# A graph layer with residual and layer norm on eight cores: the loads read contiguous blocks of DRAM

## The chip, the cores and the metric

The kernel runs on all 8 cores of one Trainium2 chip as one program. No core talks to another. Each core has TensorE (PE, matmul), VectorE (DVE), ScalarE (ACT), GpSimd (POOL) and SyncE (SP), which here only issues DMAs. The metric is the device time of the slowest core, in microseconds. The kernel before took 107.59 us, the median of 3 runs (107.04 to 108.42).

## The reference

```python
HW = jnp.einsum('bnf,fo->bno', x, W)            # B, N, F = 8, 2048, 128
A_norm = relu((adj + adj.T) * 0.5)              # adj is 2048 x 2048, fp32
D = jnp.sum(A_norm, axis=1)
d = jnp.where(D > 0, D ** -0.5, 0.0)
L = eye(N) - d[:, None] * A_norm * d[None, :]
out = relu(jnp.einsum('nm,bmo->bno', L, HW))
y = layernorm(x + out, axis=-1)                 # eps 1e-5
```

## The kernel before

The 2048 nodes are 16 tiles of 128. Each core owns four row tiles (512 rows) and four of the eight batches. It numbers the tiles so that its own come first (T = 16, OWN = 4) and computes the product of its 512 rows with all 2048 nodes. For the degrees it needs the whole symmetric sum A + A^T, so every core reads the whole of `adj`, once, 17.8 MB, and its half of `x`, 4.2 MB.

**Shells.** `adj` is read in 16 shells. Shell k holds the tiles of row k from column k on and those of column k from row k on, 2(T - k) tiles of 128 x 128 fp32 (64 KB each); the host has transposed the column ones. The shells of the own rows (k < 4) come as two loads, a near part (8, 6, 4, 2 tiles, the columns of own tiles) and a far part (24 tiles). Shells 4 to 15 are one load each, of 24, 22, ... 2 tiles. That is 272 tiles in 20 loads. The shells go into a ring of 88 tiles in SBUF (`shells`), so a load may have to wait until an earlier shell has been worked off: shell 2 for shell 0, shells 3 and 4 for shell 1, shell 5 for shell 2, and so on. `x` comes in 16 loads X[m] of 256 KB, one for each node tile, each after a shell. Each of these loads has 128 pieces, one for each SBUF partition.

SP issues all of them in one order (lines 211 to 236): near part, far part, X, next shell. The only waits in it are those for room in the ring, on `far_added` and `far_added_pool` for own shells and on `v_ready` for later ones.

**The work of an own shell k (0 to 3).** DVE adds near tiles (`near_sums`, line 428), splits the row in a high and low part for the product (`row_lo`, line 408), copies transposed tiles (line 444), and then waits for the far part and adds two groups of four far tiles (`own_sums`, line 436), while POOL adds the third (line 288). PE transposes the sums, ACT takes the relu and row sums out of PSUM, DVE adds up the degree, POOL takes its power of -1/2 (line 257). ACT and DVE scale and split X (lines 321 and 414).

**The work of a later shell k (4 to 15).** DVE adds the two halves of the shell in place (`far_sums`, line 449), ACT takes the relu and the row sum (line 364), DVE adds the row into a column accumulator V (line 479), from which PE takes column sums (line 576). PE runs the product of node tile k - 1 (line 583, three passes of high and low parts) as soon as DVE has written `xl` of that tile.

**The end.** After the last product PE multiplies by W, ACT scales, DVE and POOL do the layer norm, and SP stores the output.

Of the kernel before, what the change touches and what calls it, by code (L numbers as in the profile page):

```python
# [25 lines left out]
P = 128  # L26
# [15 lines left out]
def shell_parts(k, T, OWN):  # L42


    if k >= OWN:
        return [[(k, j, False) for j in range(k, T)] + [(j, k, True) for j in range(k, T)]]
    near = [(k, j, False) for j in range(k, OWN)] + [(j, k, True) for j in range(k, OWN)]
    return [near, [(j, k, False) for j in range(OWN, T)] + [(k, j, True) for j in range(OWN, T)]]
# [17 lines left out]


def gnn_resnorm(nc, x, adj, W, out):
    _, T, NB, F = x.shape
    OWN = out.shape[2]  # L70
    NOWN = OWN * P
    FAR = T - OWN
# [5 lines left out]
    with ExitStack() as ctx:  # L78
        def sb(name, shape, dt=F32):
            return ctx.enter_context(nc.sbuf_tensor(name, shape, dt))  # L80

        def sem(name):
            return ctx.enter_context(nc.semaphore(name))

        shells = sb("shells", [P, RING_TILES * P])
# [4 lines left out]
        X = sb("X", [P, T, NB, F])  # L90
# [59 lines left out]
        x_in = [sem(f"x{k}_in") for k in range(T)]  # L150
# [60 lines left out]
        @block.sync  # L211
        def _(sp):

            x_after = [[] for k in range(T)]
            for m in range(T):
                x_after[m if m < X_PROMPT else m + 1 if m < X_LATE else T - 1].append(m)
            at = 0
            for k in range(T):
                if frees[k] is not None:
                    old = frees[k]  # L220
                    if old < OWN:

                        sp.wait_ge(far_added, (FB - 1) * (old + 1))
                        sp.wait_ge(far_added_pool, old + 1)
                    elif old < T - 2:

                        sp.wait_ge(v_ready, old - OWN + 1)
                start = places[k]
                for part, s in zip(shell_parts(k, T, OWN), shell_in[k]):
                    sp.dma_start(shells[:, start * P:(start + len(part)) * P], adj[:, at * P:(at + len(part)) * P])\  # L230
                      .then_inc(s, 16)
                    start += len(part)
                    at += len(part)
                for m in x_after[k]:
                    sp.dma_start(X[:, m], x[:, m]).then_inc(x_in[m], 16)
            sp.dma_start(Wsb[:, :], W).then_inc(w_in, 16)
            for u, (b, t0, t1) in enumerate(units):
                sp.wait_ge(out_ready[u], 1)
                sp.dma_start(out[b, :, t0:t1], res[:, b, t0:t1]).then_inc(stored, 16)
            sp.wait_ge(stored, 16 * len(units))  # L240
# [435 lines left out]
```

## Time and profile before

| | |
|---|---|
| median of 3 runs | 107.59 us |
| the profiled execution | 107.58 us |
| its span, on the slowest core (core 5) | 105.8 us |
| spans of all cores | 102.4 to 105.8 us |
| PE busy | 70.1 us (66%) |
| DVE busy | 69.7 us (66%) |
| ACT busy | 54.7 us (52%) |
| POOL busy | 41.7 us (39%) |
| DMA, share of 16 engines' span on SP's queue | 70.8% |
| HBM read | 22.09 MB |

The table is of core 5. Busy shares are averages over the span: a DMA share of 70.8% is made of a long stretch in which the DMA engines are busy all the time and one in which no load is left. A DMA engine counts as busy while a packet of its own is under way, also while that packet waits for memory; so the share says whether work was queued, and GB/s says how fast it moved.

### The profile page before, as it was taken

The numbers are of one execution on the slowest core, as the hardware profiler recorded it, in microseconds if no ns is written. First come the engines' busy times: TensorE is split into PE (matmuls) and PEld (weight loads), VectorE is DVE, ScalarE is ACT, GpSimd is POOL, SyncE is SP. The second block draws the span as 40 slices with busy tenths as digits, with TensorE's granted clock in tenths as the row PEclk, the third lists the DMA queues.
The fourth block names the chain that finished last, engine by engine and source line by source line (L and its number), as shares of the span: only waits on it lengthen the run. The fifth ranks groups of instructions, "written<-read, shape, count | busy, mean of one in ns | idle before, by whom it ended". The sixth has DMA issues, their size and how long they took to land. (4 is left out here: it accounts for less than half of the span.)

```text
span 105.8 us, 1194 instructions; the slowest of 8 cores (102.4 to 105.8 us)
## 1 busy us (share of the span) xinstructions
PE 70.1 (66%) x348; PEld 57.5 (54%) x348; DVE 69.7 (66%) x143; ACT 54.7 (52%) x135; POOL 41.7 (39%) x50
## 2 busy tenths in 40 slices
PE   0003174179985279749977798999799999996000
PEld 0001162168864177637654676788588888895000
DVE  0006473684961655499897999999888541099980
ACT  4002037337383049174573945876656532678970
POOL 7000362853954645833415055224322230017760
PEclk9999999999999955795999999999999999999975
DMA  2999999998989999998899999999910000000045
GB/s 39 266 209 253 315 348 276 311 366 259 273 261 312 301 323 300 288 326 217 299 244 315 319 326 278 318 290 323 346 70 0 0 0 0 6 0 0 19 180 198
DMA packets 6054, 23.21 MB, mean 219 GB/s; under 512 B 672, under 2 KB 1312, under 8 KB 4896
## 3 DMA queue, kind: packets, MB, share of 16 engines
q1 hardware_dynamic: 6048, 23.14, 70.8%
q8 instruction: 3, 0.05, 0.2%
q14 instruction: 3, 0.02, 0.1%
HBM read 22.09 MB, written 1.05 MB: 219 GB/s over the span
## 5 line engine op out<-in xcount | busy, mean ns | idle before, releaser
L583 PE MATMUL psum<-S_hi,xh 128*128 128x512 f32 (+1 forms) x80 | 32.0, 400 | 4.3 <-DVE xl L414 4.0
L257 POOL TENSOR_TENSOR d<-degree,mhalf 128x1 f32<-128x1 f32 x16 | 16.1, 1006 | 37.3 <-DVE degree L469 25.7
L583 PE MATMUL psum<-S_lo,xh 128*128 128x512 f32 (+1 forms) x80 | 29.6, 370 | 0.0
L583 PE MATMUL psum<-S_hi,xl 128*128 128x512 f32 (+1 forms) x80 | 29.4, 368 | 0.0
L583 PEld LDWEIGHTS psum<-S_hi,xh 128*128 128x128 f32 x80 | 16.3, 204 | 7.7 <-DVE xl L414 5.7
L553 PE MATMUL psum<-ident,far_sum 128*128 128x128 f32 x48 | 10.5, 380 | 12.1 <-DVE far_sum L436 12.1
L321 ACT ACTIVATE xh<-X,d 128x512 fp32r<-128x512 f32 x16 | 11.5, 722 | 13.1 <-issue 8.1
L583 PEld LDWEIGHTS psum<-S_lo,xh 128*128 128x128 f32 x80 | 16.4, 205 | 2.0
L583 PEld LDWEIGHTS psum<-S_hi,xl 128*128 128x128 f32 x80 | 16.2, 202 | 2.4
L553 PEld LDWEIGHTS psum<-ident,far_sum 128*128 128x128 f32 x48 | 7.9, 195 | 14.4 <-DVE far_sum L436 14.2
L350 ACT ACTIVATE psum<-psum 128x512 f32<-128x512 f32 x12 | 7.0, 583 | 14.8 <-PE psum L553 14.8
L414 DVE SCALAR_TENSOR_TENSOR xl<-X,d,xh 128x512 fp32r<-128x512 f32 x16 | 13.0, 814 | 2.1 <-ACT xh L321 2.1
L364 ACT ACTIVATE shells<-shells 128x1536 f32<-128x1536 f32 (+11 forms) x12 | 10.8, 896 | 4.8 <-DVE shells L449 4.8
L436 DVE TENSOR_TENSOR far_sum<-shells 128x512 f32<-128x512 f32 x8 | 8.6, 1122 | 6.0 <-DMA shells<-in_adj 6.0
L449 DVE TENSOR_TENSOR shells<-shells 128x1536 f32<-128x1536 f32 (+11 forms) x12 | 12.2, 1017 | 0.0
L288 POOL TENSOR_TENSOR far_sum<-shells 128x512 f32<-128x512 f32 x4 | 7.0, 1741 | 12.0 <-DMA shells<-in_adj 12.0
L479 DVE TENSOR_TENSOR V<-V,shells 128x1408 f32<-128x1408 f32 (+10 forms) x11 | 10.4, 949 | 0.0
L303 POOL TENSOR_TENSOR rstd<-vareps,mhalf 128x4 f32<-128x4 f32 (+1 forms) x5 | 5.4, 1074 | 10.0 <-DVE vareps L529 10.0
L408 DVE SCALAR_TENSOR_TENSOR S_lo<-far_sum,S_hi 128x512 fp32r<-128x512 f32 x12 | 8.2, 684 | 0.3 <-ACT S_hi L331 0.3
L553 PE MATMUL psum<-ident,own_sum 128*128 128x128 f32 x6 | 1.9, 424 | 8.7 <-DVE own_sum L428 8.7
L331 ACT ACTIVATE S_hi<-far_sum 128x512 fp32r<-128x512 f32 x12 | 7.4, 617 | 0.0
L428 DVE TENSOR_TENSOR own_sum<-shells 128x512 f32<-128x512 f32 (+3 forms) x4 | 2.0, 504 | 7.8 <-DMA shells<-in_adj 7.8
(43 smaller groups left out, 76.3 us busy)
## 6 DMA issues: line engine op xcount, KB each, us to landing
shells<-in_adj SPq DMA_DIRECT2D x5, 1536.0 KB, 12.6
X<-in_x SPq DMA_DIRECT2D x16, 256.0 KB, 11.6
shells<-in_adj SPq DMA_DIRECT2D x1, 1408.0 KB, 18.2
shells<-in_adj SPq DMA_DIRECT2D x1, 1280.0 KB, 13.3
shells<-in_adj SPq DMA_DIRECT2D x1, 1152.0 KB, 8.4
shells<-in_adj SPq DMA_DIRECT2D x2, 512.0 KB, 8.8
shells<-in_adj SPq DMA_DIRECT2D x1, 1024.0 KB, 11.7
shells<-in_adj SPq DMA_DIRECT2D x1, 896.0 KB, 10.5
```

The source lines that it names most:

```text
L257: pool.tensor_tensor(d[:, k:k + 1], degree[:, k:k + 1], mhalf[:, 0:1], ALU.pow).then_inc(d_ready, 1)
L288: pool.tensor_tensor(far_sum[:, i:i + GT, cols(k)], by_tile(tiles(k, j, k, False, GT)), by_tile(tiles(k, k, j, True, GT)), ALU.add).then_i ...
L321: act.activation(xh[:, k % XRING], X[:, k].rearrange("p b f -> p (b f)"), ACT.Copy, scale=d[:, k:k + 1]).then_inc(xh_ready, 1)
L331: act.activation(S_hi[:, k], own_sum[:, k] if k < OWN else far_sum[:, k - OWN], ACT.Relu, accum_out=row_part[:, k, 0:1]).then_inc(hi_done, 1)
L364: act.activation(far_row(k), far_row(k), ACT.Relu, accum_out=row_part[:, k, 1:2])\
L408: dve.scalar_tensor_tensor(out=S_lo[:, k], in0=own_sum[:, k] if k < OWN else far_sum[:, k - OWN], scalar=0.0, in1=S_hi32[:, k], op0=ALU.ma ...
L414: dve.scalar_tensor_tensor(out=xl[:, k % XRING], in0=X[:, k].rearrange("p b f -> p (b f)"), scalar=d[:, k:k + 1], in1=xh32[:, k % XRING], ...
L436: dve.tensor_tensor(far_sum[:, i * GT:(i + 1) * GT, cols(k)], by_tile(tiles(k, j, k, False, GT)), by_tile(tiles(k, k, j, True, GT)), ALU.a ...
L449: dve.tensor_tensor(far_row(k), far_row(k), tiles(k, k, k, True, T - k), ALU.add).then_inc(row_added, 1)
L479: dve.tensor_tensor(beyond, beyond, tiles(k, k, k + 1, False, T - k - 1), ALU.add)\
L553: last = pe.transpose(in_psum(name)[:, cols(i)], source, ident[:, :])
L583: last = pe.matmul(Y[u], xs[:, m % XRING, b * F:(b + 1) * F], S[:, m, t0 * P:t1 * P], start=(m == 0 and i == 0), stop=(m == T - 1 and i == 2))
```

## The change

The arrays in DRAM are laid out in another way by the host, and the loads read them accordingly. Before, the packed `adj` is one matrix of 128 rows; a row has 272 x 128 fp32 (139,264 bytes), and a load of n tiles takes 512n bytes out of each of the 128 rows, at a distance of 139,264 bytes. After, each load's 128 pieces stand one behind the other in DRAM: the pieces are as long as before (512n bytes) and their distance is their own length, so one load reads one block of 64n KB. For `x`, the pieces are 2,048 bytes; their distance was 32,768 bytes and is now 2,048. The places in SBUF, the number of loads, their order and waits, and all that the engines compute are as they were.

```diff
-    _, T, NB, F = x.shape
+    T, _, NB, F = x.shape
...
                 for part, s in zip(shell_parts(k, T, OWN), shell_in[k]):
-                    sp.dma_start(shells[:, start * P:(start + len(part)) * P], adj[:, at * P:(at + len(part)) * P])\
-                      .then_inc(s, 16)
+                    block_of = adj[at * P * P:(at + len(part)) * P * P].rearrange("(p c) -> p c", p=P)
+                    sp.dma_start(shells[:, start * P:(start + len(part)) * P], block_of).then_inc(s, 16)
                     start += len(part)
                     at += len(part)
                 for m in x_after[k]:
-                    sp.dma_start(X[:, m], x[:, m]).then_inc(x_in[m], 16)
+                    sp.dma_start(X[:, m], x[m]).then_inc(x_in[m], 16)
...
             packed[rows] = np.concatenate(
-                [adj_tiles[order[i], :, order[j], :].T if transposed else adj_tiles[order[i], :, order[j], :]
-                 for k in range(T) for part in shell_parts(k, T, OWN) for i, j, transposed in part], axis=1)
+                [np.concatenate([adj_tiles[order[i], :, order[j], :].T if transposed else adj_tiles[order[i], :, order[j], :]
+                                 for i, j, transposed in part], axis=1).reshape(-1)
+                 for k in range(T) for part in shell_parts(k, T, OWN)])
...
-            "in_x": np.ascontiguousarray(x_tiles[group * NB:(group + 1) * NB][:, order].transpose(2, 1, 0, 3)),
+            "in_x": np.ascontiguousarray(x_tiles[group * NB:(group + 1) * NB][:, order].transpose(1, 2, 0, 3)),
```

## Rows read from the trace of the kernel before

**Rows 1.** Spans and granted TensorE clock of cores 4 and 5, a pair on die 1.
```profile
core 4: 103.9 us, clock 0.953
core 5: 105.8 us, clock 0.933
```

**Rows 2.** The page's 40 slices of 2.645 us: DMA busy tenths, GB/s, packets.
```profile
DMA  2999999998989999998899999999910000000045
GB/s 39 266 209 253 315 348 276 311 366 259 273 261 312 301 323 300 288 326 217 299 244 315 319 326 278 318 290 323 346 70 0 0 0 0 6 0 0 19 180 198
DMA packets 6054, 23.21 MB, mean 219 GB/s; under 512 B 672, under 2 KB 1312, under 8 KB 4896
```

**Rows 3.** Waits of all engines for loads: us in total, times, longest.
```profile
POOL far_sum L288 <- DMA shells<-in_adj: 12.0, 3, 9.5
DVE own_sum L428 <- DMA shells<-in_adj: 7.8, 1, 7.8
DVE far_sum L436 <- DMA shells<-in_adj: 6.0, 3, 3.3
```

**Rows 4.** DVE in order of time: start, us, [idle before <-releaser].
```profile
12.16 2.37 DVE L436 TENSOR_TENSOR far_sum<-shells 128x512 f32<-128x512 f32 x2 [1.70 <-DMA shells<-in_adj]
...
19.94 2.37 DVE L436 TENSOR_TENSOR far_sum<-shells 128x512 f32<-128x512 f32 x2 [0.99 <-DMA shells<-in_adj]
...
26.51 1.55 DVE L436 TENSOR_TENSOR far_sum<-shells 128x512 f32<-128x512 f32 x2
...
35.35 2.36 DVE L436 TENSOR_TENSOR far_sum<-shells 128x512 f32<-128x512 f32 x2 [3.27 <-DMA shells<-in_adj]
...
41.72 1.75 DVE L449 TENSOR_TENSOR shells<-shells 128x1536 f32<-128x1536 f32 x1
...
48.04 1.62 DVE L449 TENSOR_TENSOR shells<-shells 128x1408 f32<-128x1408 f32 x1
```

**Rows 5.** Issues of shells 2, 3, 4 and 5 on SP in order of time.
```profile
14.56 0.80 SPq L230 DMA_DIRECT2D shells<-in_adj  x2
...
22.33 0.80 SPq L230 DMA_DIRECT2D shells<-in_adj  x2
...
23.70 0.37 SPq L230 DMA_DIRECT2D shells<-in_adj  x1
...
29.27 0.33 SPq L230 DMA_DIRECT2D shells<-in_adj  x1
```

**Rows 6.** Issue to landing (KB, us): shells 4 and 5, the first near part, X.
```profile
shells<-in_adj SPq DMA_DIRECT2D x1, 1536.0 KB, 17.6
...
shells<-in_adj SPq DMA_DIRECT2D x1, 1408.0 KB, 18.2
...
shells<-in_adj SPq DMA_DIRECT2D x1, 512.0 KB, 7.0
...
X<-in_x SPq DMA_DIRECT2D x16, 256.0 KB, 11.6
```

**Rows 7.** Core 5 by stretches; the last two columns are DMA share and GB/s.
```profile
2.20:12.00 9.80, 0.87 (x3) 0.50 (x3) 1.85 (x3) 0.93 (x3) 0.55 (x1) 1.00 0.96 244
12.00:16.00 4.00, 2.53 (x11) 2.13 (x12) 2.92 (x3) 0.95 (x3) 2.64 (x2) 1.00 1.07 363
16.00:36.00 20.00, 12.65 (x60) 10.17 (x58) 11.44 (x23) 9.98 (x28) 11.42 (x14) 1.00 0.95 293
36.00:74.00 38.00, 31.85 (x144) 25.42 (x145) 33.34 (x46) 22.74 (x50) 15.93 (x13) 0.87 0.95 297
```

**Rows 8.** Core 4 in the second of these stretches.
```profile
12.00:16.00 4.00, 2.58 (x11) 2.19 (x12) 2.93 (x3) 1.01 (x3) 2.64 (x2) 1.00 1.01 383
```

**Rows 9.** The chain that ended last: its start, and the last links before stores.
```profile
72.08 0.74 DVE shells L449
72.82 0.60 DVE S_lo L408
73.42 0.64 DVE xl L414
...
75.48 2.87 PE psum L583 x15
...
84.72 5.62 PE psum L583 x27
```

## The prediction

> **What bounds the kernel now.** I read the cores first: core 5 is the slowest by span, and core 4 beside it is 1.9 us shorter [rows 1]. All work below is done on core 5, in one execution of 107.58 us, whose span is 105.8 us; the 1.8 us between them lie around the span, and the median of the runs, 107.59 us, is the same time, so a saving in the span is taken off 107.6 us.
>
> Second, the slices. From the second to the 29th slice, 2.6 to 77 us, the DMA engines are busy for eight or nine tenths or more, and then the loads are over [rows 2]. So the loads are never short of issued work in that time, and still they move only 209 to 366 GB/s. The stretches say it more coarsely: 244 GB/s from 2.2 to 12 us, 363 from 12 to 16, 293 from 16 to 36, 297 from 36 to 74, all at a DMA share of 0.95 to 1.07 [rows 7]. An engine that is busy at 244 GB/s and at 363 GB/s alike spends part of its busy time waiting for memory. That is the quantity which a new layout in DRAM can change, in either direction.
>
> Third, who waits for the loads. DVE waits 7.8 us for the first near part and 6.0 us, in three waits, for far parts; POOL waits 12.0 us beside it [rows 3]. In order of time the DVE waits are 1.70 us before the far part of shell 0 (at 12.16), 0.99 us before shell 1 (at 19.94), none before shell 2 (at 26.51), and 3.27 us before shell 3 (at 35.35) [rows 4]. From shell 4 on DVE shows no wait for a load. But that is closer than it looks: shell 4 is issued at 23.70 and lands 17.6 us later, at 41.3, and DVE takes it at 41.72; shell 5 is issued at 29.27, lands 18.2 us later at 47.5, and is taken at 48.04 [rows 4 to 6]. The margins are 0.4 and 0.6 us.
>
> Fourth, the chain of waits. Its end is work of DVE (shells, S_lo, xl), then of PE (the product, nearly without gaps from 75.5 us on), then the tail [rows 9]. No DMA stands there, because the chain has no load left to wait for after 77 us. What the loads set is when DVE gets to shell 4. From there on the work is DVE's and PE's own, and it moves as one block: what DVE gains at 35.35 us, it has gained at the end.
>
> So the kernel is paced by the loads up to 35.35 us, and by DVE and PE behind it, with the loads only half a microsecond ahead.
>
> **The change, part by part.** The instructions are the same in number, order and shape on all engines, SP's included: 20 loads of shells and 16 of X, with the same waits. No cost of issue is added. The pieces are as long as before, so the number of packets should stay at 6054, of which 672 are the small ones under 512 B [rows 2], and so should the 23.21 MB. The host's packing is not in the time. What is left is one term: the rate at which the same packets are served. Its size is not in the trace of before, so I bound it.
>
> *Above:* the best stretch of several microseconds in this kernel is 12 to 16 us, 363 GB/s on core 5 and 383 GB/s on core 4 at the same time [rows 7, 8]. Two neighbouring cores loading at once have thus been served at over 360 GB/s each, with the old layout. I take 363 as the upper end. *Below:* I take 276 GB/s, 7% under today's 297; the nearest row is again a stretch of this kernel, 244 GB/s in the first 10 us, when all cores start on the same shell in step [rows 7]. That row is a worst case in which start-up is included, so I go about a third of the way to it.
>
> *The value I take* is 330 GB/s, the middle between the 293 to 297 GB/s of most of the run and 363. The reason to expect a rise at all is the spread of the rates at full busy share: something other than the DMA engines makes packets wait, and pieces 136 KiB apart (X: 32 KiB) spread the pieces of one load over a far larger area of the memory than one block of 1.5 MB does. I choose the middle since nothing in the trace says how much of the waiting comes from where the pieces lie.
>
> From 297 to 330 GB/s a byte takes 10% less time. The loads start to move in the first slice, so I count from 2.65 us.
> - Far part of shell 0: (12.16 - 2.65) x 0.10 = 0.95 us earlier. DVE waited 1.70 us there, so all of it is gained.
> - Far part of shell 1: (19.94 - 2.65) x 0.10 = 1.7 us earlier. DVE is ready 0.95 us earlier and had 0.99 us of wait, 1.94 together: 1.7 us is gained.
> - Shell 2 is not waited for. Shell 3 is issued when shell 1 has been added, at 22.33, and shell 2 still is in the queue then (issued at 14.56, taken at 26.51) [rows 4, 5]. With both moved by about 1.7 us the queue does not run empty, and the rate goes on counting.
> - Shell 3: (35.35 - 2.65) x 0.10 = 3.3 us earlier. DVE is ready 1.7 us earlier and had 3.27 us of wait: 3.3 us is gained, and 1.7 us of the wait stays.
> - Shells 4 and 5: (41.3 - 2.65) x 0.10 = 3.9 and (47.5 - 2.65) x 0.10 = 4.5 us earlier, more than the 3.3 us by which DVE wants them earlier. The same holds for all later ones. What DVE shows behind it is late next: nothing; it runs from one addition into the next.
> - X: 16 loads of 256 KB, 11.6 us from issue to landing [rows 6], queued behind shells. They move with the shells and are waited for by ACT only; I cost them at nothing of their own. Were they to come at the old pace, they would still come with the shell ahead of them, as now.
>
> Sum: 107.6 - 3.3 = **104.3 us**.
>
> At the upper end, 363 GB/s, a byte takes 18% less: shell 3 could land 5.9 us earlier. DVE can use 1.7 (shell 0) + 0.99 + 3.27 = 6.0 us, so 5.9 us is gained: 101.7 us. That is also about all there is, since the waits of rows 3 are then used up but for the first.
>
> The Trainium skill (DMA: Bandwidth & Descriptors, Latency and other measured facts) reports that pieces at a pitch of 512 KiB ran at 207 GB/s per direction and at a padded pitch at 214, and that only pitches of 2 MiB and more cost much. Our 136 KiB is far under that; by this rule the layout is worth 0 to 3%, 0 to 1 us, and the time would be about 107. The same skill (HBM Reference, Specifications (TRN2)) puts a core's share of the memory that two cores have in common at about 358 GB/s, which agrees with 363 and 383 GB/s being the best stretch of the two cores here.
>
> **The rivals.**
>
> *1. The layout makes no difference (0.33).* Packets wait because two cores and 32 engines ask one memory for more than it gives, wherever the pieces lie. For it: X pieces of 2 KB at 32 KiB and shell pieces of 12 KB at 136 KiB share the queue, and no slice, whatever its mix, stands out; the rate of 12 to 16 us was reached with the old layout. Against it: the rate at full busy share differs by half between neighbouring stretches, which a plain limit does not do. The DVE waits stay at 1.70, 0.99 and 3.27 us: 107.6 us. The Trainium skill has this as a rule (Perfetto Trace Analysis, Contiguity and DMAs): contiguity matters only within the line of one SBUF partition, and that is what does not change here. I give it a third.
>
> *2. The new layout is slower (0.15).* The 16 DMA engines work at 16 groups of partitions in step. Their pieces now lie a few pieces apart, 4 to 48 KiB, where they lay hundreds of KiB apart; in step, they ask the same part of the memory at the same time. The place is the same as above, the wait for shell 3. For it: the slowest long stretch is the first, 244 GB/s, when all cores and engines are in step, and the first near part of 512 KB took 7.0 us from issue to landing [rows 6, 7]. At 276 GB/s a byte takes 7.6% more: 32.7 x 0.076 = 2.5 us later at shell 3, and the shells behind it, 0.4 to 0.6 us ahead of DVE today, then arrive too late by (41.3 - 2.65) x 0.076 - 2.5 - 0.4 = 0.0 and (47.5 - 2.65) x 0.076 - 2.5 - 0.6 = 0.3 us. That gives 107.6 + 2.8 = 110.4 us. It decides for slower by 2% from about 280 GB/s, 6% under today.
>
> **How the numbers follow.** The loads getting faster has 0.52, no difference 0.33, slower 0.15. The predicted time is that of the first, 104.3 us, with a range of its own of 101.7 to 106.6. Two per cent is 2.15 us, about what a measurement of this kernel can tell from no change: faster by more than that means under 105.4 us, a rate of 318 GB/s or more. Of the first case I put 0.45 below 105.4 and 0.07 above it; of the second 0.31 within 2% and 0.01 on each side, for the noise of the start; of the third 0.12 above 109.7 and 0.03 within. That makes 0.46 faster, 0.41 within, 0.13 slower. The range over all cases is 101.5 to 109.0: it leaves out most of the third case (0.13) and a few hundredths below, where more than the waits for loads would have to vanish.
>
> **What would show it.** The GB/s row between 2.6 and 74 us is at about 330 and its end, the slice with 70 GB/s, comes one to three slices earlier. Packets and MB stay as they are; if the packets were not 6054, the loads would not have been cut as I assume. DVE's waits before the far parts fall to about 0.8, 0.2 and 1.7 us, and its first addition of shell 4 starts at 38.4 instead of 41.72. From there to the end of the span it takes as long as now, 64.1 us. If the rate rises and the end does not move, then something between shell 3 and shell 4 is in the way (the transposes, ACT's relu, POOL), or DVE's work beside faster DMA writes takes longer. If the GB/s row is the same, rival 1 holds, and if the first slices are under 240 GB/s, rival 2.

## The result, and the profile after

The changed kernel takes 103.92 us (median of 4 runs, 103.56 to 104.20); beside it, on the same chip, the kernel before took 107.31 us. The ratio is 0.970, with a 95% interval of 0.964 to 0.976. The forecast was 104.3 us. The sum behind it is right in its total and wrong in how it is made up, which the experiments show. Medians here and below are over all executions, but a ratio and its interval leave out executions in which the cores of one die ran slower at a lower clock, so a ratio need not be the quotient of the two medians.

The page of the kernel after, of its slowest core (now core 1): the span, the rows of DMA, and the packets.

```profile
span 102.1 us, 1194 instructions; the slowest of 8 cores (100.6 to 102.1 us)
...
DMA  1989999999999999999999999999700000000145
GB/s 40 276 226 277 277 324 282 286 380 260 371 285 304 309 303 313 359 335 309 306 332 342 277 365 339 326 300 305 246 24 0 0 0 0 6 0 0 51 155 206
DMA packets 6054, 23.21 MB, mean 227 GB/s; under 512 B 672, under 2 KB 1312, under 8 KB 4896
```

The packets and megabytes are those of [rows 2]. The last slice with loads is the 30th as before, but a slice is now 2.55 us: the last load lands at 75.5 us on this core, where it landed at 78.8 us on core 5 before. The spread of the cores' spans has shrunk from 3.4 us to 1.5.

DVE of the same core in order of time, the places of [rows 4]:

```profile
12.21 2.37 DVE L436 TENSOR_TENSOR far_sum<-shells 128x512 f32<-128x512 f32 x2 [4.42 <-DMA shells<-in_adj]
...
19.77 2.37 DVE L436 TENSOR_TENSOR far_sum<-shells 128x512 f32<-128x512 f32 x2 [0.78 <-DMA shells<-in_adj]
...
26.35 1.55 DVE L436 TENSOR_TENSOR far_sum<-shells 128x512 f32<-128x512 f32 x2
...
32.05 1.56 DVE L436 TENSOR_TENSOR far_sum<-shells 128x512 f32<-128x512 f32 x2 [0.24 <-DMA shells<-in_adj]
...
38.04 1.76 DVE L449 TENSOR_TENSOR shells<-shells 128x1536 f32<-128x1536 f32 x1 [0.53 <-DMA shells<-in_adj]
...
44.24 1.63 DVE L449 TENSOR_TENSOR shells<-shells 128x1408 f32<-128x1408 f32 x1 [0.47 <-DMA shells<-in_adj]
```

The far part of shell 3 is taken at 32.05 us where it was taken at 35.35, 3.3 us earlier. From there to the end of the span it is 70.05 us, before it was 70.45. So 3.3 of the 3.7 us by which the span is shorter were gained by shell 3, and the other 0.4 between shells 3 and 4; from shell 4 on it is 64.1 us in both. Two small waits are new, 0.53 us at shell 4 and 0.47 at shell 5, where DVE had none before.

The stretches of the same core (last two columns: DMA share, GB/s), beside [rows 7]:

```profile
2.20:12.00 9.80, 0.87 (x3) 0.50 (x3) 1.85 (x3) 0.93 (x3) 0.55 (x1) 1.00 0.96 252
12.00:16.00 4.00, 2.48 (x11) 2.08 (x12) 2.93 (x3) 0.91 (x3) 2.64 (x2) 1.00 1.06 322
16.00:36.00 20.00, 14.09 (x73) 11.09 (x72) 14.31 (x25) 12.12 (x34) 13.60 (x15) 1.00 0.98 310
36.00:74.00 38.00, 30.43 (x148) 24.11 (x147) 34.16 (x49) 23.45 (x52) 15.25 (x13) 0.96 0.97 318
```

The long stretches went from 293 to 310 GB/s and from 297 to 318; the busy share rose a little too, from 0.95 to 0.98 and 0.97, so not all of that is served faster per busy engine. As a mean over the eight cores it was 297 before and 311 after from 16 to 36 us. That is 5 to 7%, not the 11% of the forecast. Over the whole way to shell 3, from 2.65 to 35 us, the mean over the cores rose only from 293 to 301 GB/s, 2.7%. And yet the time came out as forecast.

### The profile page after: what moved, and what is told of

Read it like the earlier page. It is cut to its first block and busy times, and to the rows that moved or that the text cites. A ratio compares the mean times of both kernels' runs of the same rounds, so it can differ in the third digit from the quotient of the medians.

```text
span 102.1 us, 1194 instructions; the slowest of 8 cores (100.6 to 102.1 us)
## 1 busy us (share of the span) xinstructions
PE 67.1 (66%) x348; PEld 54.6 (53%) x348; DVE 70.2 (69%) x143; ACT 54.9 (54%) x135; POOL 41.7 (41%) x50
## 2 busy tenths in 40 slices
DMA packets 6054, 23.21 MB, mean 227 GB/s; under 512 B 672, under 2 KB 1312, under 8 KB 4896
## 5 line engine op out<-in xcount | busy, mean ns | idle before, releaser
L583 PE MATMUL psum<-S_hi,xh 128*128 128x512 f32 (+1 forms) x80 | 30.9, 386 | 6.3 <-DVE xl L414 5.8
L583 PE MATMUL psum<-S_lo,xh 128*128 128x512 f32 (+1 forms) x80 | 28.3, 354 | 0.0
L583 PE MATMUL psum<-S_hi,xl 128*128 128x512 f32 (+1 forms) x80 | 28.3, 354 | 0.0
L583 PEld LDWEIGHTS psum<-S_hi,xh 128*128 128x128 f32 x80 | 15.5, 194 | 9.9 <-DVE xl L414 8.2
L583 PEld LDWEIGHTS psum<-S_hi,xl 128*128 128x128 f32 x80 | 15.4, 192 | 2.2
L414 DVE SCALAR_TENSOR_TENSOR xl<-X,d,xh 128x512 fp32r<-128x512 f32 x16 | 14.0, 875 | 2.1 <-ACT xh L321 2.1
L553 PEld LDWEIGHTS psum<-ident,far_sum 128*128 128x128 f32 x48 | 7.1, 181 | 14.6 <-DVE far_sum L436 13.1
L436 DVE TENSOR_TENSOR far_sum<-shells 128x512 f32<-128x512 f32 x8 | 7.8, 1022 | 5.4 <-DMA shells<-in_adj 5.4
L517 DVE TENSOR_TENSOR far_sum<-far_sum,X 128x512 f32<-128x512 f32 (+1 forms) x5 | 2.9, 581 | 4.6 <-ACT far_sum L382 4.6
L576 PEld LDWEIGHTS psum<-ones,V 128*128 128x128 f32 x22 | 3.9, 202 | 3.8 <-issue 3.3
```

The source lines that it names most:

```text
L414: dve.scalar_tensor_tensor(out=xl[:, k % XRING], in0=X[:, k].rearrange("p b f -> p (b f)"), scalar=d[:, k:k + 1], in1=xh32[:, k % XRING], ...
L436: dve.tensor_tensor(far_sum[:, i * GT:(i + 1) * GT, cols(k)], by_tile(tiles(k, j, k, False, GT)), by_tile(tiles(k, k, j, True, GT)), ALU.a ...
L553: last = pe.transpose(in_psum(name)[:, cols(i)], source, ident[:, :])
L583: last = pe.matmul(Y[u], xs[:, m % XRING, b * F:(b + 1) * F], S[:, m, t0 * P:t1 * P], start=(m == 0 and i == 0), stop=(m == T - 1 and i == 2))
```

## The experiments

Each was timed beside the kernel before on its own chip. That kernel's median went from 106.2 to 108.1 us from one chip to another, so ratios are compared, and microseconds only between kernels that ran together.

**One half at a time.** e1 takes the new layout for the adjacency only, e2 for x only.

```diff
 # e1: as the change, but x as it was
+                    sp.dma_start(X[:, m], x[:, m]).then_inc(x_in[m], 16)
...
 # e2: as before, but
+                    sp.dma_start(X[:, m], x[m]).then_inc(x_in[m], 16)
```

> Only the adjacency loads read contiguous blocks; x keeps its rows at a pitch of 32 KiB. Theory A (the bytes that lie close together are served faster, in proportion): adjacency is 17.8 of 22.1 MB, so some 80% of the 3.4 us gain, 104.6 us. Theory B (the pitch of x, a power of two with pieces of 2 KB, was what hurt): no gain here, 107.3 us.

> Only the x loads read contiguous blocks. Theory A: some 20% of the gain, 106.6 us. Theory B: the whole gain, 103.9 us. If e1 and e2 both reach 103.9 us, the gain is capped by something other than the rate.

Measured: e1 104.62 us, ratio 0.986 (0.977 to 0.994); e2 105.48 us, ratio 0.991 (0.986 to 0.996); the kernel before on this chip 106.75. Both intervals lie below 1, so each half gains by itself, though by less than 2%. Theory B is out, since e1 gains without x. The gains are 1.4% and 0.9%, where both together gave 3.0% on another chip; x has 19% of the bytes that are read and gives about a third, though the intervals leave 19% possible. Theory A's 104.6 us for e1 is a ratio of 0.975, just outside e1's interval.

**Strided, but at another distance.** e3 and e4 keep the old layout and pad each of the 128 adjacency rows.

```diff
+PAD = 30720            # e3: rows of 256 KiB; e4: PAD = 1024, rows of 140 KiB
...
-                 for k in range(T) for part in shell_parts(k, T, OWN) for i, j, transposed in part], axis=1)
+                 for k in range(T) for part in shell_parts(k, T, OWN) for i, j, transposed in part]
+                + [np.zeros((P, PAD), adj.dtype)], axis=1)
```

> The old layout, with each of the 128 adjacency rows padded from 139,264 to 262,144 bytes; the same bytes are read in the same pieces. Theory A (being contiguous is what counts): 107.3 us as before, or a little slower. Theory C (the distance between pieces decides which part of the memory they ask, and a large power of two is the worst): slower by over 2%, 110 us or more.

> The old layout, with each adjacency row padded by 4 KiB to 143,360 bytes. Theory A: 107.3 us as before. Theory C: if 139,264 bytes (17 times 8 KiB) is a poor distance, then an odd number of 4 KiB does as well as the contiguous blocks, 104 to 105 us.

Measured: e3 106.07 us, ratio 1.000 (0.996 to 1.004); e4 104.25 us, ratio 0.982 (0.970 to 0.994). Padding by 4 KiB, with not one piece touching another, gives as much as making the adjacency contiguous (e1), as far as the intervals tell. So what pays is mainly no longer being 136 KiB apart, and not being contiguous. Theory C is half right: the distance counts, but the large power of two is no worse than 136 KiB, so "a power of two is the worst" falls.

**The loads alone.** e5 and e6 leave out all arithmetic and keep the 37 loads (20 of shells, 16 of X, and W). Their output is four stores of X and not the result of the layer.

```diff
                 if frees[k] is not None:
                     old = frees[k]
-                    if old < OWN:
-                        sp.wait_ge(far_added, (FB - 1) * (old + 1))
-                        sp.wait_ge(far_added_pool, old + 1)
-                    elif old < T - 2:
-                        sp.wait_ge(v_ready, old - OWN + 1)
+                    for s in shell_in[old]:
+                        sp.wait_ge(s, 16)
```

> The loads alone with the old layout: the same 37 loads in the same order, a shell waiting only until the load of the shell whose place it takes has landed; all arithmetic is left out, and four stores of x follow as output. Prices the rate by itself. All theories: if the rate of 297 GB/s in the full kernel is that of the memory and the DMA engines, it is the same here, 22.1 MB in 74 us, and the span about 80 us; if the engines' work in SBUF or the waits for room slow the loads, it is well over 297 GB/s here.

> The loads alone with the contiguous blocks. If the layout raises the rate by itself: the GB/s of the full kernels differ by 5% (297 to 311 from 16 to 36 us, 306 to 323 from 35 to 70 us, means over cores), so the span is 5% of 74 us, 3.5 us, under the loads alone with the old layout. If the higher rate of the changed kernel comes from loads being issued earlier, the two are the same.

Measured on one chip: e5 86.25 us (86.00 to 86.82), e6 82.07 us (81.89 to 83.04), against 108.08 for the kernel before. The layout is worth 4.2 us of the loads by themselves. The page's lines on packets of e5, and then of e6:

```profile
DMA packets 7440, 23.14 MB, mean 274 GB/s; under 512 B 656, under 2 KB 3088, under 8 KB 6288
```

```profile
DMA packets 7440, 23.14 MB, mean 285 GB/s; under 512 B 656, under 2 KB 3088, under 8 KB 6288
```

(The packets are more than the full kernel's 6054 because the stores of X go out in 2048 packets of 512 B.) With the old layout the loads alone run at 309 GB/s from 16 to 36 us, mean over cores, where the full kernel had 297 on another chip: the engines' work and the waits for room cost about 4%. With the new layout the loads alone run at 322 GB/s there, and from 36 to 70 us at 330 in place of 309. So the layout raises the rate with no engine at work; the time falls by 4.8%. e5's span missed its 80 us: it is 84.5, since the last load lands at 78.6 us on that core and the stores follow.

e7 to e9 ran together on another chip. In e7 both distances are padded, in e9 only the adjacency's; e8 is e6 once more.

```diff
 # e7: PAD = 1024 as in e4, and x with two more tiles in a row (36 KiB)
     _, T, NB, F = x.shape
+    T -= 2
```

> The loads alone, strided as in the old layout, but with both distances changed: the adjacency's from 136 to 140 KiB, x's from 32 to 36 KiB. Theory A (being contiguous is what counts): 86.25 us, as the loads alone with the old layout. Theory C (the distance between pieces is what counts, and 136 and 32 KiB, multiples of 8 KiB, are poor ones): 82 us, as with the contiguous blocks, though no two pieces touch.

> The loads alone with the contiguous blocks once more, on the same chip as the padded ones: 82.1 us. It is the number that the padded ones are compared with.

> The loads alone, only the adjacency's distance changed to 140 KiB, x at 32 KiB. Theory C, in proportion to the bytes: 83 us, since 80% of the bytes are adjacency. If the adjacency's distance gave all of it: 82 us. Theory A: 86 us.

Measured: e7 81.21 us (80.60 to 81.33), e8 80.38 (80.01 to 80.67), e9 82.26 (81.88 to 82.83), with 106.18 for the kernel before. e5's ratio of 0.799 would be 84.8 us here. So other distances alone give 3.6 us, and contiguous blocks 4.4; with the ratio carried over from another chip, both are estimates. That e8 is 0.8 us under e7 was measured side by side. The stretches of core 5 in e5 and then in e7 (POOL, clock, DMA share, GB/s):

```profile
16.00:36.00 20.00, 0.00 (x0) 1.00 0.99 311
36.00:66.00 30.00, 0.00 (x0) 1.00 0.98 312
```

```profile
16.00:36.00 20.00, 0.00 (x0) 1.00 0.99 333
36.00:66.00 30.00, 0.00 (x0) 1.00 0.99 334
```

Both are strided loads of the same pieces, at the same busy share. (They are from two chips, so the times above are the firmer evidence.)

**Where the rest of the gain comes from.** Five per cent of rate are 32.7 x 0.05 = 1.6 us at shell 3, and 3.3 us were seen. A load has landed when the last of its 16 shares has, one share for each DMA engine, and the trace holds the time of each of the 16 semaphore increments. I took from these, for the 37 loads of every core, the time from the first share to the last, and from the mean share to the last:

```
kernel                    first to last   mean to last   (us, mean over 37 loads x 8 cores)
before                        3.75            1.91
e2  x only                    3.20            1.67
e1  adjacency only            2.86            1.54
e4  adjacency at 140 KiB      2.79            1.43
after                         2.28            1.23
e5  loads alone, old          5.23            2.51
e7  loads alone, padded       2.98            1.59
e6  loads alone, new          2.74            1.54
e8  loads alone, new again    2.57            1.38
```

With the new layout the 16 shares of a load land closer together. The last share now comes 1.23 us behind the mean in place of 1.91, 0.7 us less, which no GB/s row shows. (Of the loads alone, e5 and e6 ran on one chip, e7 and e8 on another.) It can be seen at the start. The first far part and first near part from issue to landing, on core 5, before:

```profile
shells<-in_adj SPq DMA_DIRECT2D x1, 1536.0 KB, 11.0
...
shells<-in_adj SPq DMA_DIRECT2D x1, 512.0 KB, 7.0
```

and after, on the same core:

```profile
shells<-in_adj SPq DMA_DIRECT2D x1, 1536.0 KB, 10.3
...
shells<-in_adj SPq DMA_DIRECT2D x1, 512.0 KB, 4.3
```

Core 5 was among the late ones before: over the eight cores the near part took 3.7 to 7.1 us before and 3.3 to 4.8 after, 5.4 and 4.0 in the mean, while from 2.65 to 12 us the mean over cores was 259 GB/s before and 262 after. That the rate stood still there belongs to this pair of executions: in the loads alone it rose from 254 to 270 GB/s in the same stretch.

Averaged over the eight cores, DVE takes the far part of shell 0 at 12.24 us before and 11.18 after, and that of shell 3 at 33.59 and 31.40, 2.2 us earlier. The same 16 increments of this one load say what that is made of. Its last share landed at 33.56 us before and lands at 31.24 now, 2.3 us earlier; its mean share went from 31.60 to 30.47 us, 1.1 us, and the last share's distance behind the mean from 1.97 to 0.78 us, 1.2 us. From e5 to e6, the loads alone on one chip, the same two parts are 1.15 and 0.64 us. So both are there, and how much each gives is known only roughly, each trace being one execution. The remaining 1.1 us of the 3.3 are the slowest core: it was 1.8 us behind the mean at shell 3 before (35.35 against 33.59), and is 0.65 behind it now (32.05 against 31.40). That is not chance in one execution: the span of the slowest core is 1.5 to 2.0 us over the mean of the eight, averaged over the executions of the kernel before on each of four chips (33 executions), and 0.7 and 1.0 us for the changed kernel on two chips (10 executions).

**What is left.** With X loaded one shell later, less stands ahead of shells 4 and 5.

```diff
-X_PROMPT = 8
+X_PROMPT = 3           # e11; e12: X_PROMPT = 0
```

> The changed kernel once more, as the number with which the next two are compared on the same chip: 97% of the kernel before.

> The changed kernel with each X from X[3] on loaded one shell later (X_PROMPT 3 in place of 8). If the loads still pace the way to shells 4 and 5, as DVE's waits of 0.4 to 1.1 us there say, 256 KB (0.8 us) less ahead of them gives 0.5 us: 103.4 us where the changed kernel has 103.9. If what is left is DVE's and PE's own work, no change, or up to 0.5 us slower where ACT then waits for X.

> The same from X[0] on (X_PROMPT 0). The far part of shell 1 comes 0.8 us earlier too, but X[0] lands at about 20 us where ACT wants it at 18.4. Loads pace the start: 0.5 to 1 us faster than the changed kernel. ACT's wait for X[0] to X[2] delays DVE: the same or slower by up to 1 us.

Measured on one chip, with 106.62 us for the kernel before: e10 103.26 us, ratio 0.972 (0.968 to 0.977); e11 103.38 us, ratio 0.973 (0.969 to 0.978); e12 102.99 us, ratio 0.967 (0.962 to 0.972). e11 missed its 0.5 us: no change. e12 is 0.3 us under e10, less than these intervals can tell. The waits of its slowest core point to why no more came:

```profile
ACT xh L321 <- DMA X<-in_x: 6.7, 3, 3.1
DVE far_sum L436 <- DMA shells<-in_adj: 5.0, 2, 3.3
```

ACT now waits 6.7 us for X, which on the slowest core of the changed kernel it did not. On the other cores of e12 it waits 7.7 to 17.8 us for X, and in e10 on none. Neither version can be said to beat the changed kernel.

## Why the prediction was right

- **What bounds the kernel: right.** The loads pace it up to shell 3, and DVE and PE carry the rest nearly as one block (70.45 and 70.05 us from shell 3 to the end, 64.1 us from shell 4 to the end in both, as forecast). That the engines spend busy time waiting for memory, and that the layout changes this, was right; e5 and e6 show it with no engine at work.
- **Nothing else changes: right.** 6054 packets, 23.21 MB, the same instructions.
- **The rate: mis-sized.** The step took 330 GB/s, 11% more than 297, the middle between most of the run and the best stretch. It became 310 to 318 on the slowest core, 6 to 7% more, and 5% more in the mean over the cores from 16 to 36 us; at the mean share of shell 3's far part, which is where the rate counts, it was worth 1.1 us and not 3.3. The best stretch was not what a better layout reaches: from 12 to 16 us it fell from 363 to 322 GB/s, the mean over cores from 354 to 338. Part of 363 is in the way it is counted: its DMA share is 1.07, and it can pass 1 because packets count whole in the stretch in which they start; as an estimate, 363/1.07 is 339 GB/s. That it was otherwise a catching-up after the slow first 10 us, in which 8 cores had been served unevenly, is argued, not shown.
- **The missing term: evenness.** The sum had mean rate only. The last of 16 shares sets the landing, and at shell 3 it came 1.2 us nearer to the mean (0.7 us over all loads); the slowest core came 1.1 us nearer to the others. These two made up for the rate: by the landings 1.1 us of mean share, 1.2 of evenness and 1.0 of the slowest core, where the forecast had 3.3 us of rate alone. That the total agrees is luck; two errors cancel.
- **The waits, place by place.** Far part of shell 0: 0.95 us was forecast, the mean over cores is 1.06, though slowest core against slowest core it is nothing (12.16 and 12.21), and the wait there grew from 1.70 to 4.42 us because the near part came 2.7 us earlier. Shell 1: 1.7 us was forecast, and it is 1.1 in the mean over cores and 0.17 on the slowest (19.94 and 19.77). Shell 3: 3.3 us forecast, 3.3 seen; but "1.7 us of the wait stays" was wrong, it is 0.24, since DVE itself was ready no earlier on this core (about 31.8 us against 32.1). Shells 4 and 5: "late next: nothing" was wrong, they are 0.53 and 0.47 us late. The one large wait behind shell 1 (3.27 us) has given way to three small ones, at shells 3, 4 and 5. The end of the loads was forecast one to three slices earlier and came 3.3 us earlier, 1.2 slices of 2.645 us.
- **The rivals.** No difference: ruled out, the time is 3.0% less. With it goes, for this case, the rule of the Trainium skill (Perfetto Trace Analysis, Contiguity and DMAs) that contiguity matters only within a partition's line. This case does not agree: the lines within a partition are the same in all versions, and e4, which changes only the distance between them, has a ratio of 0.982. The Trainium skill (DMA: Bandwidth & Descriptors, Latency and other measured facts) has pitches from 2 MiB on costing much and 512 KiB little, from which the prediction estimated 0 to 1 us. Here the gain was 3.4 us, and 136 KiB against 140 KiB made 1.8%. Slower in step: not seen, the first 10 us have 262 GB/s in place of 259. The prediction also called 363 and 383 GB/s in agreement with the share of a core that it quotes from the Trainium skill; both lie above that figure, and the DMA share of 1.07 shows how rough so short a stretch is.

What stays open: why 136 and 256 KiB are poor distances and 140 KiB is a good one. 136, 256 and x's 32 KiB are multiples of 8 KiB, and 140 and 36 KiB are odd multiples of 4 KiB, which would fit; but the contiguous blocks have distances from 1 to 12 KiB, 8 KiB among them, and are at least as good. How addresses go to the parts of the memory was not tried any further. Open too is why the 16 shares and the eight cores are served more evenly, and whether that and the higher rate have one cause: they came together in every faster version of the full kernel, and no run parts them.

## What to carry to other kernels

Where DMA engines are busy all the time and GB/s still differs from stretch to stretch, the layout in DRAM is worth a try, even if every piece is kilobytes long; 4 KiB of padding at the end of each row gave most of it here (an estimated 3.6 of 4.4 us in the loads alone, with both arrays padded). Price it by the landing of the load that an engine waits for on the slowest core, not by mean GB/s alone: the last of 16 shares sets it. The loads alone, without arithmetic, show such a gain more clearly than the full kernel (4.2 us of 86 against 3.4 of 107).

## What was not expected of the hardware

Pieces 140 KiB apart are served faster than the same pieces 136 KiB apart: ratio 0.982 (0.970 to 0.994) for the full kernel with the adjacency alone padded; for the loads alone 0.774 of the kernel before in place of 0.799 (each against the kernel before on its own chip), and 0.762 with x padded as well. A distance of 256 KiB is no worse than 136. And a layout changes how far apart the 16 shares of a load land, which mean GB/s does not show: 2.28 us from first to last in place of 3.75, and a first load of 512 KB that takes 4.0 us in place of 5.4, mean over the cores, at 262 and 259 GB/s in that stretch.
